# Operands of the base product put together beside the first pass, in a kernel with a conditional matrix product, a base matrix and gated low-rank experts

## The edit

The seven operands are put together in eight steps, two in each of quads 1 to 4. In a step `load_w` brings two 128 x 512 parts of W_org, `turn_w` turns them into the two banks of `w_ps`, ScalarE copies two pieces (`take_w`), VectorE makes the four differences (`sum_w`) in a staging tile, and `store_t` writes all seven pieces to a new DRAM tensor `t_dram`. The staging tiles are in the place of `blk_0` and `blk_1`. Each operand is loaded whole from `t_dram` into its place (`load_t`) when that is free and split there (`split_t`). The places of operands and buffers are new. The second pass begins with pairs 14 and 15, whose sums remain in `blk_0` and `blk_1` and are neither stored nor loaded (`pair`), and the order in which the operands are split is new.

```diff
+    t_dram = nc.dram_tensor("t_dram", [NS, P, 4, N], F32, kind="Internal").ap()
...
+        w_raw = at("w_raw", 198656, [P, 2, 2, 2 * P])
+        st = [at(f"st_{i}", 182272 + 8192 * i, [P, NS, 2, P]) for i in range(2)]
...
-        org_at = [[122880, 90112], [131072, 98304]]
-        org_f = [[at(f"org_f_{c}{h}", org_at[c][h], [P, 4, N]) for h in range(2)] for c in range(2)]
-        tb_at = {P1: 57344, P2: 73728, P3: 106496, P7: 139264, P5: 0, P6: 16384, P4: 32768}
+        tb_at = {P1: 122880, P2: 139264, P6: 57344, P7: 73728, P5: 90112, P3: 106496, P4: 0}
...
+        tb_f = [at(f"tb_f{n}", tb_at[n] + 8192, [P, 4, N]) for n in range(NS)]
...
-        blkx = at("blkx", 122880, [P, 2, 2, N])
-
-        blk = [at(f"blk_{n}", (182272, 190464, 131072)[n], [P, 4, N]) for n in range(3)]
+        blkx = at("blkx", 45056, [P, 2, 2, N])
+        blk = [at(f"blk_{n}", (182272, 190464, 16384)[n], [P, 4, N]) for n in range(3)]
...
+        def pair(p):
+            return (p + NP - 2) % NP
...
             def store_r(j, b, ready):
                 sp.wait_ge(ready, j + 1)
-                sp.dma_start(r_dram[j, :, b, :], blk[j % 2][:, b, :]).then_inc(r_stored[j % 2], 16)
-
-            def load_org(c):
-                if c < 4:
-                    sp.wait_ge(y_done, 2 * (T - 3 + c))
-                else:
-
-                    sp.wait_ge(org_turned, 2 * (c - 3))
-                sp.dma_start(x_sb[:, c % 4, :], org_v[c]).then_inc(org_loaded[c % 4], 16)
-
-            def load_yb(p):
-                for n in range(4 * p, 4 * p + 4):
+                sp.dma_start(r_dram[j, :, b, :], blk[j % 2][:, b, :]).then_inc(blk_stored[j % 2], 16)
+            def load_w(s):
+                c, k = s // 2, s % 2
+                if s >= 1:
+                    sp.wait_ge(w_turned, s)
+                for h in range(2):
+                    sp.dma_start(w_raw[:, h, :, :],
+                                 org_v[c + 4 * h].rearrange("p (a f) -> p a f", a=2)[:, :, 2 * P * k:2 * P * (k + 1)]
+                                 ).then_inc(w_loaded, 16)
+            def store_t(s):
+                c, k = s // 2, s % 2
+                sp.wait_ge(t_sum, 4 * (s + 1))
+                for i in range(2):
+                    sp.dma_start(t_dram[:, :, 2 * k + i, c * P:(c + 1) * P].rearrange("n p f -> p n f"),
+                                 st[s % 2][:, :, i, :]).then_inc(blk_stored[s % 2], 16)
+            def load_t(n):
+                sp.dma_start(tb_f[n][:, :, :].rearrange("p k f -> p (k f)"),
+                             t_dram[n].rearrange("p k f -> p (k f)")).then_inc(t_loaded[n], 16)
...
+            load_w(0)
+            for q in range(NQ - 1):
                 j0, j1 = 2 * q, 2 * q + 1
                 n, t = 8 * (q + 1), 4 * (q + 1)
                 for m in range(4):
-                    if q < NQ - 1:
-                        store_y(n + 2 * m)
-                        store_y(n + 2 * m + 1)
-                        if q < NQ - 2:
-                            load_x(t + 4 + m)
-                            load_cw(t + 4 + m)
-                        else:
-                            load_org(m)
-                    else:
-                        load_org(4 + m)
-                store_r(j0, 0, c11_ready)
-                store_r(j0, 3, c22_ready)
-                store_r(j0, 1, c12_ready)
-                store_r(j0, 2, c21_ready)
-                if q == NQ - 1:
-
-                    for s in (P1, P2, P4):
-                        sp.wait_ge(ga_hi[s], NP - 1)
-                        sp.wait_ge(ga_lo[s], NP - 1)
-                    for s in range(4):
-                        sp.wait_ge(s_ready[s], NP - 1)
-                    load_yb(0)
-                    sp.wait_ge(r_stored[0], 64 * (NP // 2))
-                    load_r(0)
-                store_r(j1, 0, c11_ready)
-                store_r(j1, 3, c22_ready)
-                store_r(j1, 1, c12_ready)
-                store_r(j1, 2, c21_ready)
-            sp.wait_ge(r_stored[1], 64 * (NP // 2))
-            load_r(1)
-
-            sp.wait_ge(tb_hi, 5)
-            sp.wait_ge(tb_lo, 5)
-            sp.wait_ge(tb_sum, 2)
-            load_yb(1)
-
-            sp.wait_ge(tb_hi, 6)
-            sp.wait_ge(tb_lo, 6)
+                    store_y(n + 2 * m)
+                    store_y(n + 2 * m + 1)
+                    if q < NQ - 2:
+                        load_x(t + 4 + m)
+                        load_cw(t + 4 + m)
+                    if 1 <= q <= 4 and m % 2 == 0:
+                        step = 2 * (q - 1) + m // 2
+                        store_t(step)
+                        if step < 7:
+                            load_w(step + 1)
+                if q == NQ - 2:
+                    sp.wait_ge(y_done, 2 * T)
+                    for i in range(2):
+                        sp.wait_ge(blk_stored[i], 64 * q + 128)
+                    load_t(P2)
+                for j in (j0, j1):
+                    store_r(j, 0, c11_ready)
+                    store_r(j, 3, c22_ready)
+                    store_r(j, 1, c12_ready)
+                    store_r(j, 2, c21_ready)
+            load_yb(0, 0)
+            for r in range(2):
+                sp.wait_ge(y_lo[r], T)
+            sp.wait_ge(y_summed, 2 * T)
+            for n in range(8):
+                sp.wait_ge(y_stored[n], 16 * NQ)
+            load_t(P1)
+            sp.wait_ge(h_done, EC * NQ)
+            load_t(P6)
+            load_t(P7)
+            for n in (P1, P2, P4):
+                sp.wait_ge(ga_hi[n], NP - 1)
+                sp.wait_ge(ga_lo[n], NP - 1)
+            for n in range(4):
+                sp.wait_ge(s_ready[n], NP - 1)
+            load_yb(0, 1)
+            load_t(P5)
+            load_t(P3)
+            sp.wait_ge(up_done[P6], NP)
+            sp.wait_ge(up_done[P7], NP)
+            load_t(P4)
+            sp.wait_ge(up_done[P4], NP)
+            load_yb(1, 0)
+            load_yb(1, 1)
             load_xb(0, 0)
             load_xb(0, 1)
+            for i in range(2):
+                sp.wait_ge(blk_stored[i], 64 * (NQ - 1) + 128)
+            load_r(2)
...
-            def split_org(n):
-                copy(tb[0][n][:, :, :], TBF[n], tb_hi)
-
-            def take_org(c):
-                act.wait_ge(org_turned, 2 * c + 1)
-                if c == 0:
-
-                    act.wait_ge(y_lo[0], T)
-                    act.wait_ge(y_lo[1], T)
-                    act.wait_ge(y_summed, 2 * T)
-                    for n in range(8):
-                        act.wait_ge(y_stored[n], 16 * NQ)
-                if c < 4:
-                    copy(org_f[0][0][:, :, c * P:(c + 1) * P], y_ps[:, 0, :].rearrange("p (k n) -> p k n", k=4), org_a)
-                else:
-                    act.wait_ge(org_turned, 2 * c + 2)
-                    copy(org_f[1][1][:, :, (c - 4) * P:(c - 3) * P],
-                         y_ps[:, 1, :].rearrange("p (k n) -> p k n", k=4), org_c)
+            def split_t(n, part=slice(0, 4)):
+                act.wait_ge(t_loaded[n], 16)
+                copy(tb[0][n][:, part, :], tb_f[n][:, part, :], tb_hi)
+            def take_w(s):
+                q, i = s // 2 + 1, s % 2
+                act.wait_ge(w_turned, s + 1)
+                act.wait_ge(blk_stored[i], 64 * q + 32 * (q - 1))
+                copy(st[i][:, P1:P2 + 1, :, :].rearrange("p n k f -> p (n k f)"), w_ps[:, 0, :], w_copied)
+                copy(st[i][:, P3, :, :].rearrange("p k f -> p (k f)"), w_ps[:, 1, 2 * P:4 * P], w_copied)
...
+                if not more:
+                    split_t(P2)
                 split_z(q)
                 if more:
                     copy_y(n)
                     copy_y(n + 1)
-                else:
-                    take_org(0)
+                if 1 <= q <= 4:
+                    take_w(2 * q - 2)
                 if q == 0:
                     for m in range(EC):
                         act.wait_ge(up_loaded[m], 16)
...
-            def split_org(n, value):
+            def split_t(n, value, part=slice(0, 4)):
                 dve.wait_ge(tb_hi, value)
-                sub(tb[1][n][:, :, :], TBF[n], tb[0][n][:, :, :], tb_lo)
-
-            def take_org(c):
-                dve.wait_ge(org_turned, 2 * c + 2)
-                if c == 0:
-
-                    dve.wait_ge(y_lo[1], T)
-                    for n in range(8):
-                        dve.wait_ge(y_stored[n], 16 * NQ)
-                nc.vector.tensor_copy(org_f[1][0][:, :, c * P:(c + 1) * P],
-                                      y_ps[:, 1, :].rearrange("p (k n) -> p k n", k=4)).then_inc(org_b, 1)
-
-            def sum_org(c):
-
-                cols = slice((c - 4) * P, (c - 3) * P)
-                dve.wait_ge(org_turned, 2 * c + 1)
-                dve.wait_ge(tb_lo, 1)
-                b12 = y_ps[:, 0, :].rearrange("p (k n) -> p k n", k=4)
-                sub(org_f[0][0][:, :, cols], b12, org_f[0][0][:, :, cols], t1_part)
-                dve.wait_ge(org_c, c - 3)
```

(229 more changed lines are left out.)

13 lines of the change are left out of this document (1 added, 12 removed).

## What the kernel has to compute

```python
x0 = x                                               # (64, 64, 1024) float32
y = einsum('bct,bcd->bdt', x, cond_weights[cond])    # 16 matrices of 64 x 64
base = einsum('bsi,oi->bso', y, W_org)               # W_org (1024, 1024)
q = einsum('bi,ki->bk', y.mean(axis=1), Wq)
coef = softmax(einsum('bk,ek->be', q, keys) / sqrt(128))
h = einsum('bsi,eir->bser', y, lora_down)            # 8 experts of rank 64
delta = einsum('be,bser,ero->bso', coef, h, lora_up)
out = x0 + base + delta
```

## Baseline

| | before |
|---|---|
| median of 3 runs | 760.37 us (759.01 to 762.1) |
| the profiled execution | 759.43 us, span 757.6 us |
| TensorE busy | 710.0 us, 94% |
| VectorE busy | 489.7 us, 65% |
| ScalarE busy | 239.2 us, 32% |
| GpSimd busy | 127.4 us, 17% |
| DMA | 128.10 MB, mean 169 GB/s |
| chain of waits, by engine | PE 83%, issue 6%, DVE 5%, POOL 3%, DMA 1%, ACT 1% |

### Profiler output for the unedited kernel

The page is one execution under the profiler, slowest core; times in us unless marked ns, Lnnn a source line. Parts: engine busy times, 40 slices in busy tenths (PEclk is TensorE's granted clock), DMA queues, the critical chain, the costliest instruction groups (busy, mean ns, idle before and its releaser), DMA issues.

```text
span 757.6 us, 10562 instructions
## 1 busy us (share of the span) xinstructions
PE 710.0 (94%) x3385; PEld 594.4 (78%) x3385; DVE 489.7 (65%) x785; ACT 239.2 (32%) x455; POOL 127.4 (17%) x113
## 2 busy tenths in 40 slices
PE   5878999999999999999996829999999999999996
PEld 5766888888888888888885628888888888888885
DVE  3478466465565655746546697777776767676763
ACT  4246235153361432624413540222222222222220
POOL 1630000000000000000000002333333333333332
PEclk9979999999999999999999969999999999999999
DMA  8983344443444425335221545666666666666643
GB/s 214 291 238 124 125 129 144 129 143 115 143 140 139 134 106 165 127 124 154 98 84 56 200 161 161 218 221 222 216 223 219 217 222 226 219 221 217 224 150 106
DMA packets 83672, 128.10 MB, mean 169 GB/s; under 512 B 18458, under 2 KB 51234, under 8 KB 81570
## 3 DMA queue, kind: packets, MB, share of 16 engines
q1 hardware_dynamic: 83280, 127.36, 52.5%
q10 hardware_dynamic: 338, 0.07, 0.0%
HBM read 77.07 MB, written 50.33 MB: 168 GB/s over the span
## 4 chain that ended last, share of the span: by engine, by line
PE 83%; issue 6%; DVE 5%; POOL 3%; DMA 1%; ACT 1%; SPq 0%; POOLq 0%; DVEq 0%; ACTq 0%
PE x_ps L1300 22%; PE w_ps L1300 16%; PE x_ps L1239 10%; PE h_ps L1202 10%; PE x_ps L1202 10%; PE w_ps L1239 8%; PE y_ps L1179 6%; DVE tb_l L761 1%; DVE org_f L761 1%; PE y_ps L1289 1%; POOL down_l L468 1%; POOL tu_l L463 1%; DMA blkx<-in_x_dram 1%; POOL yq_l L449 1%; POOL blk L475 1%
## 5 line engine op out<-in xcount | busy, mean ns | idle before, releaser
L475 POOL TENSOR_TENSOR blk<-blk,blkx 128x512 f32<-128x512 f32 x64 | 97.6, 1525 | 325.6 <-DMA blkx<-in_x_dram 195.1
L764 DVE TENSOR_TENSOR blk<-w_ps,blk 128x512 f32<-128x512 f32 x96 | 66.0, 688 | 89.5 <-PE w_ps L1239 45.1
L1300 PE MATMUL x_ps<-tb_h,ba_h 128*128 128x512 f32 x256 | 100.8, 394 | 15.1 <-DVE blk L764 14.1
L1300 PE MATMUL x_ps<-tb_h,ba_l 128*128 128x512 f32 x256 | 100.4, 392 | 0.0
L1300 PE MATMUL x_ps<-tb_l,ba_h 128*128 128x512 f32 x256 | 100.2, 391 | 0.0
L513 ACT ACTIVATE ba_h<-bs 128x512 fp32r<-128x512 f32 x64 | 38.0, 625 | 130.8 <-DVE bs L761 130.8
L1300 PE MATMUL w_ps<-tb_h,ba_l 128*128 128x512 f32 x192 | 74.7, 389 | 0.0
L1300 PE MATMUL w_ps<-tb_l,ba_h 128*128 128x512 f32 x192 | 74.7, 389 | 0.0
L1300 PE MATMUL w_ps<-tb_h,ba_h 128*128 128x512 f32 x192 | 74.7, 389 | 0.0
L1300 PEld LDWEIGHTS x_ps<-tb_h,ba_h 128*128 128x128 f32 x256 | 48.5, 189 | 26.6 <-DVE blk L764 15.2
L764 DVE TENSOR_TENSOR blk<-x_ps,blk 128x512 f32<-128x512 f32 x64 | 42.5, 682 | 36.0 <-PE x_ps L1300 36.0
(11 more groups left out here) (97 smaller groups left out, 1380.3 us busy)
## 6 DMA issues: line engine op xcount, KB each, us to landing
x_sb<-in_x_dram SPq DMA_DIRECT2D x32, 512.0 KB, 4.0
y_dram<-y_full SPq DMA_DIRECT2D x64, 256.0 KB, 2.7
r_dram<-blk SPq DMA_DIRECT2D x64, 256.0 KB, 2.4
yb<-y_dram SPq DMA_DIRECT2D x32, 512.0 KB, 7.5
blk<-r_dram SPq DMA_DIRECT2D x16, 1024.0 KB, 6.7
blkx<-in_x_dram SPq DMA_DIRECT2D x32, 512.0 KB, 7.0
out_dram<-blk SPq DMA_DIRECT2D x64, 256.0 KB, 3.9
x_sb<-in_L_ffn_W_org_dram SPq DMA_DIRECT2D x8, 512.0 KB, 3.6
```

The costliest lines, as they stand in the source:

```text
L475: pool.tensor_tensor(blk[p % 3][:, b, :], blk[p % 3][:, b, :], blkx[:, h, n, :], ALU.add).then_inc(x_added, 1)
L764: nc.vector.tensor_tensor(dst, a, b, ALU.add).then_inc(done, 1)
L1300: mm = nc.tensor.matmul(bank, ba[s][n][:, k, :], tb[w][n][:, k, :], start=(first and k == 0 and i == 0), stop=(k == 3 and i == 2), skip_gr ...
```

## A guess before measuring

TensorE was taken to bound the kernel up to quad 7, VectorE's putting together and splitting after it. 760.4 - 30 + 3 + 3.5 + 1 = about 738, less 1 to 2 for clock: 737 us, between 728 and 747.

## Measured

The edit saved 3.3% of the run time.

The changed kernel takes 736.08 us (median of 4 runs, 735.66 to 737.1) beside 760.17 us of the kernel before on the same chip. The ratio is 0.9665, with a 95% interval from 0.9643 to 0.9687: 24 us less. The span of the profiled execution went from 757.6 to 733.9 us, 23.7 less. TensorE's busy time stays (710.0 and 710.5 us), so its share rose from 94 to 97%; DMA moved 138.61 MB, against 128.10.

The account below looks back on a forecast made before the run.

Parts of the forecast that it names:

- Where the kernel was bound: Through most of the first pass TensorE bounds; in the last 21.91 us before the base product VectorE is busy for 21.05.
- What can be won there: From quad 7's start to 450.11 us: 78.2 us holding 41.0 of needed work, so 37 us of turning, waits and low clock.
- The clock's own term: First base matmuls: they should no longer meet a reduced clock (0.90 in the first pair), 1 to 2 us less.
- What the moved transposes cost: Quads 1 to 4: 64 transposes, up to 8.4 us busy, cost 7 to 8 us; the eight steps perhaps 1 us more.
- Waits that stay: Splits of P1, P2, P6 hold TensorE some 3 us in quad 7; P7, P5, P3, P4 cost 3 to 4 in first pair.
- The sums that are not loaded: Start of the second pass: the first loads of sums vanish, off the path, with no gain counted in the sum.

## Looking back

### Why the prediction was right in its sum and wrong in its parts

**The main cause.** The kernel is 24 us faster because the putting together of the seven operands (turns, copies and subtractions) no longer stands between the first pass and the base product. From the start of quad 7, the last of the first pass, to base_6 of the second pair (the third base product in a pair's order), TensorE lost 33.8 us to waits, turning and low clock; it loses 3.1 us there now, for 7.0 us of transposes put into quads 1 to 4. The largest piece is the putting together itself: the kernel before with the transposes, copies and differences left out of quad 7 had a span of 739.3 us against 757.6, and this stretch was 18.2 us shorter. Of the remaining 12.4 us of the stretch, moving back the splits of P1, P2 and P6 (and the first half of P7's) costs 5.0 us in the changed kernel, and going back to the old order of pairs 6.9 us (5.4 and 7.6 by the spans, in which the start of the program differs too). These two sum to 11.9 of the 12.4; they were undone one at a time and not together, so that they add up is likely and not shown. The order of pairs put alone into the kernel before changed nothing (ratio 0.9999).

**Where the kernel was bound.** Said: up to quad 7 TensorE is the bound, and behind it VectorE, which puts operands together and splits them. Right. VectorE was busy 21.05 of the last 21.91 us before base_6 of the first pair, and TensorE 7.60. Taking the assembly, 12.8 us of VectorE (4 copies of 0.69, 8 differences of 0.68 and 2 of 2.29 us) and about 7 us of TensorE, out of it brought 18.2 us.

**What can be won there.** Said: the 78.2 us from quad 7's start to 450.11 us hold 41.0 us of work, so 37 us are lost. That step failed. It took 450.11 us, where the chain of waits resumes on TensorE, for the start of the base product; in fact base_1 and base_2 of the first pair had run by then, 2 x 2.72 = 5.4 us of work that were counted as lost. Measured to a point that both kernels pass, base_6 of the second pair, 33.8 us were lost, with the low clock in it. The clock's own term, 1 to 2 us, was of the right size: base_6 of the first pair took 4.74 us against 2.72 at full clock, 2.0 us more, and the changed kernel has a granted clock of 1.00 throughout that stretch; it rightly came on top of the 37, which ended where base_6 began, so that the whole was counted as 38.7 where 33.8 were lost.

**What the moved transposes cost.** Said: 7 to 8 us in quads 1 to 4 where TensorE is full, and perhaps 1 us of waits. Measured: quads 1 to 4 take 49.87 us in place of 48.13, 1.75 each and 7.0 in all, with no wait; with every turn made twice the kernel took another 6.9 us. A transpose is 272 ns long in the trace and the group of 64 had 8.4 us busy, but sixteen of them, in two groups of eight, take 1.75 us of TensorE's stream, 0.109 us each: the price is the spacing, not the length. The forecast of 7 to 8 us leaned on those 8.4 us and was a little high for it. The Trainium skill, TensorE: Matmul & The Clock Gate, Part 4: PE-mode transpose, names about 275 ns for a 128x128 transpose in a kernel, measured on bf16 data, most of it latency of the access to SBUF; the length here, for float32, agrees, and the spacing is what TensorE's full stream pays in these quads.

**Waits that stay.** Said: 3 us in quad 7 for splits ahead of the up operands, and 3 to 4 us in the first pair. Measured: 3.1 us in both together, of which 1.8 are waits. The term was too large by more than half. The order of VectorE's work is at least part of the reason: with the splits of P1, P2 and P6 put late, and that of P7 made in one piece, the kernel took 741.5 us, 5.4 more, which is near what had been forecast as waits. In the changed kernel half-size splits between other work (1.22 us each) and a split of P2 at the head of quad 7 found time that VectorE had free. It has none left behind quad 7: 26.26 of 26.40 us busy. The Trainium skill, VectorE: DVE Perf Modes, The perf-mode tier table, has 2293 ns for a float32 `tensor_tensor` of 2048 elements; the split was 2283 ns before, and the table has the float32 `tensor_tensor` at 1x only, so that on VectorE what could be bettered was its place.

**The sums that are not loaded.** Said: the first loads of sums vanish, off the path. Wrong for the changed kernel, and true for the one before. With the old order of pairs the changed kernel takes 744.05 us, 7.6 us more in the span and 6.9 in the stretch between the passes: the first pair's sums are loaded only when pair 14's have been stored, and y of the second pair waits in SP's queue until pair 15's have landed in DRAM. With y put ahead of those stores 4.0 of the 6.9 us came back; the other 2.9 stayed, with a store of 7.6 us and a load of 7.0 us one behind the other on the chain of waits. In the kernel before, the new order of pairs gives a ratio of 0.9999, and its longest wait on VectorE stayed at 13.3 us: VectorE's chain there was longer than these transfers.

So 737 us was near 736.08 by luck in part, because two errors went against each other: what could be won was counted about 5 us too high (37.2 and 1.5 of clock against 33.8 with the clock in it), and what stays of waits 4.4 us too high (3 + 3.5 + 1 against 3.1).

### What to carry to other kernels

When work is taken out of a gap between two stages, count the gap between two points that both kernels pass in the same state, and subtract all work that lies in it; the first instruction that the chain of waits names behind a gap need not be the first of its stage. After one chain in a gap is cut, the next one (here a store and reload, and a load behind it in an issuing queue) may already be waiting, and a part that is worth nothing alone can be worth nearly a third of the whole with the others (6.9 of 23.8 us here). Small preparing work can go into a stage in which only one engine is full; price its share on that engine by the spacing of its instructions there, 0.109 us for a transpose here, and not by their length.

### What was not expected of the hardware

In the kernel before with the new order of pairs the profiled execution had a granted clock of 0.78 between 405 and 436 us, where TensorE did the up products between waits of 2 to 3.4 us, and groups of six matmuls took up to 2.56 us against 1.36; the kernel before shows 1.00 in the same stage behind the same waits. The runs of that kernel spread over 759.25 to 767.04 us. The kernel before spreads as far, from 759.75 us at a mean granted clock of 0.984 to 768.03 at 0.969 in 13 runs on that chip. In the changed kernel the longest wait in that stage is 0.8 us, and 4 runs lie within 1.5 us (735.66 to 737.1) at 0.989 to 0.993. That the waits open the door to a low clock in some executions fits this, but wasn't tested by itself.

```profile
405.00:436.00 31.00, 22.90 (x86) 18.20 (x85) 13.95 (x24) 11.88 (x21) 0.00 (x0) 0.78 0.10 35
```

One split of 128x2048 took 3.02 us in the changed kernel against 2.28 of its kind. It began at 432.1 us; what held it wasn't looked into.
